# Edge products in two 64-row tiles of TensorE, a second PSUM bank for gathered rows, and x loaded once per class

## The edit

Four things are changed. The edge products are cut into two tiles of 64 rows of TensorE (`r`), each half as wide and each with its own PSUM banks, two groups deep (`PRES`) where it was three. `far_x` has two banks, used in turn. `x` is no longer loaded a second time for `x_be`: each class, once be is added, lies in one of five buffers `xb`, from which it goes to `x_parts` and is stored to `x_be`, row by row of 64 floats. The order of the first two turns is changed accordingly: a table of the far tiles is made one group later, the first edge loads come ahead of the load of `dst`, and only the first group's rows are added during setup.

```diff
-            pe.wait_ge(rows_added, TURN * turn + q + 1)
+            s, u = q % SLOTS, q % PRES
+            pe.wait_ge(rows_added, TURN * turn + q + SLOTS + 1 - PRES)
...
             for h in range(HALVES):
-                w = QUARTERS * D
-                mm = nc.tensor.matmul(pre[:, s, h * w:(h + 1) * w], edge[:, s, h * P:(h + 1) * P], We_diag[:],
-                                      start=be_in_rows, stop=(be_in_rows or h == HALVES - 1))
+                for r in range(ROW_TILES):
+                    mm = nc.tensor.matmul(pre[:, r, u, h * RT_W:(h + 1) * RT_W],
+                                          edge[r * RT:(r + 1) * RT, s, h * P:(h + 1) * P],
+                                          We_diag[r * RT:(r + 1) * RT, :],
+                                          start=be_in_rows, stop=(be_in_rows or h == HALVES - 1))
...
-        def sp_load_raw(sp, i):
-            if i >= 2:
-                sp.wait_ge(x_be_stored[i % 2], 16 * (i // 2))
-            sp.dma_start(xb_part[i % 2], x_raw_parts[i]).then_inc(raw_loaded[i % 2], 16)
-        def dve_add_be(dve, i):
-            dve.wait_ge(raw_loaded[i % 2], 16 * (i // 2 + 1))
-            part = xb_part[i % 2].rearrange("p (r f) -> p r f", f=D)
-            nc.vector.tensor_tensor(part, part, be_all[0:XB_P].unsqueeze(1).to_broadcast((XB_P, XB_ROWS, D)),
-                                    ALU.add).then_inc(be_added, 1)
-        def sp_store_x_be(sp, i):
-            sp.wait_ge(be_added, i + 1)
-            sp.dma_start(x_be_parts[i], xb_part[i % 2]).then_inc(x_be_stored[i % 2], 16)
+        def sp_store_x_be(sp, k):
+            sp.wait_ge(class_added, k + 1)
+            done = x_be_stored[k % XB_BUFFERS]
+            if k < FULL:
+                to = x_be[k * CLASS:(k + 1) * CLASS].rearrange("(b p) f -> p b f", p=P)
+                sp.dma_start(to, xb[k % XB_BUFFERS]).then_inc(done, 16)
...
         def dve_class_add(dve, k):
             dve.wait_ge(class_loaded[k % 2], 16 * (k // 2 + 1))
+            if k >= XB_BUFFERS:
+                dve.wait_ge(rest_made, k - XB_BUFFERS + 1)
+                dve.wait_ge(x_be_stored[k % XB_BUFFERS], stored_by(k - XB_BUFFERS))
...
-            buffer = HOT_BUFFER[FAR_ITEMS.index((q, t))]
+            nth = FAR_ITEMS.index((q, t))
+            buffer, bank = HOT_BUFFER[nth], nth % 2
             pe.wait_ge(far_hot_ready, i + 2)
-            pe.wait_ge(far_masked, i + 1)
+            pe.wait_ge(far_masked, i + (2 if nth == 0 else 1))
...
-                sp.dma_start(rel[:], dst).then_inc(dst_loaded, 16)
                 for s in range(SLOTS):
                     sp.dma_start(edge[:, s, :], edges[s]).then_inc(edge_loaded[s], 16)
+                sp.dma_start(rel[:], dst).then_inc(dst_loaded, 16)
...
-                    sp_src_rows(sp, 0)
-                    sp_load_raw(sp, 0)
-                    sp_load_raw(sp, 1)
                     for q in range(TURN):
-                        if q < 4:
-                            sp_src_rows(sp, q + 1)
-                        if q == 4:
+                        for k in range(*CLASSES_AT[q]):
+                            sp_store_x_be(sp, k)
+                        if q < len(TABLES):
+                            sp_src_rows(sp, q)
+                        else:
                             sp_store_keys(sp)
-                        if q < XB_PARTS:
-                            sp_store_x_be(sp, q)
-                        if q + 2 < XB_PARTS:
-                            sp_load_raw(sp, q + 2)
                         sp_index(sp, 1, q, far=False)
                         sp_edge(sp, *at(1, q, 1))
...
-                for q in range(SLOTS):
-                    dve_rows(dve, 0, q, far=False)
+                dve_rows(dve, 0, 0, far=False)      # earlier, ahead of the wait for dst_loaded
...
                     for q in range(TURN):
                         group(0, q)
-                        first, after = CLASSES_AT[q]
-                        for k in range(first, after):
-                            dve_class_add(dve, k)
-                            if k > first:
-                                dve_rest(dve, k - 1)
-                        dve_rest(dve, after - 1)
-                        if q >= 1:
-                            dve_add_be(dve, q - 1)
-                        if q >= 2:
-                            dve_table(dve, q - 2)
+                        if q:
+                            for k in range(*CLASSES_AT[q - 1]):
+                                dve_rest(dve, k)
+                        for k in range(*CLASSES_AT[q]):
+                            dve_class_add(dve, k)
+                        if q >= 3:
+                            dve_table(dve, q - 3)
```

More of the change, by code:

```diff
@@ L55 @@
 HALVES = TG // QUARTERS
+ROW_TILES = 2
+RT = P // ROW_TILES
+RT_QUARTERS = QUARTERS // ROW_TILES
+RT_W = RT_QUARTERS * D
+PRES = 2
 FAR_TURN = 2
@@ L82 @@
 CLASSES_AT = [(0, 2), (2, 4), (4, 6), (6, 8), (8, 10), (10, NCLASSES)]
[L83 to L86, removed]
+XB_BUFFERS = 5
 WIN = 64
@@ L100 @@
 NW = NPAD // GWIN
+assert TURN % PRES == 0 and TG == HALVES * QUARTERS
 assert LEFT_TURNS >= 2 and SLOTS == 3 and FAR_TURN < TURNS_PER_CHUNK and NPAD % GWIN == 0 and CN % 2 == 0
@@ L146, in build @@
         src_rows = spare[:, 0:P * TG].bitcast(I32).rearrange("p (e t) -> p e t", t=TG)
-        xb_part = [spare[0:XB_P, P * TG + i * XB_ROWS * D:P * TG + (i + 1) * XB_ROWS * D] for i in range(2)]
+        xb = [spare[:, P * TG + i * CX:P * TG + (i + 1) * CX].rearrange("p (b f) -> p b f", f=D)
+              for i in range(XB_BUFFERS)]
         far_mask = sb("far_mask", [P, NFAR_ALL, CB], BF16)
@@ L152, in build @@
         x_be = nc.dram_tensor("x_be", (N, D), F32, kind="Internal").ap()
-        x_be_parts = x_be.rearrange("(p i r) f -> i p (r f)", p=XB_P, i=XB_PARTS)
-        x_raw_parts = x.rearrange("(p i r) f -> i p (r f)", p=XB_P, i=XB_PARTS)
         const = sb("const", [P, 3 + GWIN + NG + NCLASSES])
@@ L160, in build @@
         class_node = const[:, 3 + GWIN + NG:]
-        We_diag = sb("We_diag", [P, QUARTERS * D])
+        We_diag = sb("We_diag", [P, RT_W])
         be_all = sb("be_all", [P, D])
@@ L189, in build @@
         rstd = sb("rstd", [P, 2, BLOCKS])
-        pre = psum("pre", [P, SLOTS, 512])
+        pre = psum("pre", [P, ROW_TILES, PRES, HALVES * RT_W])
         win = psum("win", [P, 512])
-        far_x = psum("far_x", [P, 512])
+        far_x = psum("far_x", [P, 2, 512])
         dve_const = psum("dve_const", [P, WIN + NCLASSES])
@@ L204, in build @@
         class_added = sem("class_added")
-        raw_loaded, be_added, x_be_stored = (
-            [sem("raw_loaded0"), sem("raw_loaded1")], sem("be_added"), [sem("x_be_stored0"), sem("x_be_stored1")])
+        x_be_stored = [sem(f"x_be_stored{i}") for i in range(XB_BUFFERS)]
         first_loaded = sem("first_loaded")
@@ L282, in pe_sums, with by_row_tile @@
         def pe_sums(pe, turn, q, be_in_rows):
-            s = q % SLOTS
-            pe.wait_ge(rows_added, TURN * turn + q + 1)
+            s, u = q % SLOTS, q % PRES
+            pe.wait_ge(rows_added, TURN * turn + q + SLOTS + 1 - PRES)
             if not be_in_rows:
-                nc.tensor.matmul(pre[:, s, :], ones_b[:], be_group[:], start=True, stop=False)
+                for r in range(ROW_TILES):
+                    nc.tensor.matmul(pre[:, r, u, :], ones_b[:], be_group[:, 0:HALVES * RT_QUARTERS, :],
+                                     start=True, stop=False)
             pe.wait_ge(edge_loaded[s], 16 * filled(turn, q))
             for h in range(HALVES):
-                w = QUARTERS * D
-                mm = nc.tensor.matmul(pre[:, s, h * w:(h + 1) * w], edge[:, s, h * P:(h + 1) * P], We_diag[:],
-                                      start=be_in_rows, stop=(be_in_rows or h == HALVES - 1))
+                for r in range(ROW_TILES):
+                    mm = nc.tensor.matmul(pre[:, r, u, h * RT_W:(h + 1) * RT_W],
+                                          edge[r * RT:(r + 1) * RT, s, h * P:(h + 1) * P],
+                                          We_diag[r * RT:(r + 1) * RT, :],
+                                          start=be_in_rows, stop=(be_in_rows or h == HALVES - 1))
             mm.then_inc(pre_ready, 1)
+        def by_row_tile(ap):
+            return ap.rearrange("p (h r x) -> p h r x", h=HALVES, r=ROW_TILES)
         def dve_rows(dve, turn, q, far, last=False):
@@ L301, in dve_rows @@
                 dve.wait_ge(far_row_ready, far_index(turn, q, TG - 1) + 2)
-            dve.wait_ge(pre_ready, g + 1 + SLOTS)
-            nc.vector.tensor_tensor(msg[:, s, :], pre[:, s, :], rows[:, s, :], ALU.add).then_inc(rows_added, 1)
+            dve.wait_ge(pre_ready, g + 1 + SLOTS + (0 if last else PRES - 1))
+            nc.vector.tensor_tensor(by_row_tile(msg[:, s, :]),
+                                    pre[:, :, q % PRES, :].rearrange("p r (h x) -> p h r x", h=HALVES),
```

(93 more changed lines are left out.)

## The computation

```python
src, dst = (edge_index[0], edge_index[1])
msg = jax.nn.relu(x[src] + edge_attr @ We + be)
aggr = jax.ops.segment_sum(msg, dst, num_segments=x.shape[0])
h = (1.0 + eps_gin) * x + aggr
h = jax.nn.relu(h @ W1 + b1) @ W2 + b2
h = jnp.where(h >= 0, h, NEG_SLOPE * h)
mu = jnp.mean(h, axis=-1, keepdims=True)
var = jnp.mean((h - mu) ** 2, axis=-1, keepdims=True)
h = (h - mu) / jnp.sqrt(var + LN_EPS) * gamma + beta
x = _layernorm(x + h, axis=-1)
```

## The kernel as it stood

| | before |
|---|---|
| time, median of 3 runs | 3544.81 us (3542.68 to 3544.86) |
| profiled execution: time, span | 3541.99 us, 3540.1 us |
| PE busy | 3319.8 us (94%), of it `far_x` products 2615.0 us (L583), edge products 436.1 us (L291) |
| POOL busy | 2634.2 us (74%), of it 2672 gathers from `x_be` 2535.5 us, 949 ns each |
| DVE busy | 2180.4 us (62%) |
| granted clock of PE, mean | 0.978 of full speed |

### Its profile

How to read it: one execution, slowest core, us unless ns; L and a number is a source line. 1 busy time by engine, 2 the same in 40 slices (tenths; PEclk the granted TensorE clock), 3 DMA queues, 4 the chain that set the end, 5 groups by cost and what they waited for, 6 DMA issues and landing times.

```text
span 3540.1 us, 61849 instructions
## 1 busy us (share of the span) xinstructions
PE 3319.8 (94%) x19713; PEld 2646.7 (75%) x19713; DVE 2180.4 (62%) x2869; ACT 342.0 (10%) x526; POOL 2634.2 (74%) x2772
## 2 busy tenths in 40 slices
PE   2499999999999999999999999999999999999997
PEld 1277777777777777777777777777777777777775
DVE  5455656656666666666656656556556556666655
ACT  1001101001001001001001001001011011011001
POOL 5677777777777777777777777777777777777775
PEclk6699999999999999999999999999999999999998
DMA  5322222222222222222222222222222222222221
GB/s 165 101 51 52 54 53 51 55 52 51 55 52 53 53 52 55 50 51 57 51 51 57 51 51 54 52 55 51 53 55 53 51 55 53 50 53 54 51 54 41
DMA packets 280328, 199.46 MB, mean 56 GB/s; under 512 B 118394, under 2 KB 232257, under 8 KB 280042
## 3 DMA queue, kind: packets, MB, share of 16 engines
q0 software_dynamic: 88576, 90.88, 12.1%
q1 hardware_dynamic: 184984, 95.03, 10.3%
q10 hardware_dynamic: 6738, 13.16, 1.3%
HBM read 192.16 MB, written 6.64 MB: 56 GB/s over the span
## 4 chain that ended last, share of the span: by engine, by line
PE 48%; DMA 16%; POOL 11%; DVE 11%; issue 11%; DVEq 2%; SPq 1%; ACT 0%; POOLq 0%; ACTq 0%
PE far_x L583 38%; POOL rows L248 11%; DMA rows<-x_be,index 7%; DMA index<-src_groups 6%; PE pre L291 6%; PE win L313 3%; DVE wide_hot L593 3%; DVE far_hot L571 2%; DVE msg L303 2%; PE far_x L585 1%; DVEq L334 1%; DMA x_be<-wide_hot 1%; PE ps_node L355 1%; DMA wide_hot<-x_rows 1%; DVE y L405 0%
## 5 line engine op out<-in xcount | busy, mean ns | idle before, releaser
L248 POOL DMA_INDIRECT rows<-x_be,index x2672 | 2535.5, 949 | 814.4 <-issue 767.8
L583 PE MATMUL far_x<-x_parts,far_hot 128*128 128x512 f32 x10920 | 2615.0, 395 | 25.4 <-DVE wide_hot L593 24.8
L583 PEld LDWEIGHTS far_x<-x_parts,far_hot 128*128 128x128 f32 x10920 | 2020.1, 188 | 467.2 <-issue 41.0
L593 DVE TENSOR_TENSOR wide_hot<-far_x,far_mask 128x512 f32<-128x512 f32 x455 | 313.9, 690 | 909.4 <-PE far_x L585 876.9
L571 DVE TENSOR_TENSOR far_hot<-far_key,dve_const 128x1664 fp32r<-128x1664 int32 x455 | 855.0, 1879 | 0.1
L320 ACT ACTIVATE msg<-msg 128x512 f32<-128x512 f32 x403 | 254.4, 631 | 2692.9 <-DVE msg L303 2690.6
L291 PE MATMUL pre<-We_diag,edge 128*128 128x256 f32 x1612 | 436.1, 394 | 72.3 <-DVE msg L303 59.5
L303 DVE TENSOR_TENSOR msg<-pre,rows 128x512 f32<-128x512 f32 x403 | 276.2, 685 | 293.7 <-DMA rows<-x_be,index 249.6
L291 PEld LDWEIGHTS pre<-We_diag,edge 128*128 128x128 f32 x1612 | 282.1, 193 | 142.6 <-issue 49.0
L313 PEld LDWEIGHTS win<-onehot,msg 128*64 128x64 f32 x6448 | 225.3, 140 | 159.3 <-issue 159.3
L599 DVE TENSOR_REDUCE rows<-wide_hot 128x64 f32<-128x512 f32 x455 | 312.4, 687 | 27.8
(11 more groups left out here) (75 smaller groups left out, 300.8 us busy)
## 6 DMA issues: line engine op xcount, KB each, us to landing
edge<-edge_groups SPq DMA_DIRECT2D x403, 128.0 KB
rows<-x_be,index POOLq DMA_INDIRECT x2672
far_key<-far_keys SPq DMA_DIRECT2D x455, 64.0 KB
index<-src_groups SPq DMA_DIRECT2D x403, 4.0 KB
x_class<-x_classes ACTq DMA_DIRECT2D x13, 256.0 KB, 2.9
hT<-x_T ACTq DMA_DIRECT2D x2, 1568.0 KB, 14.5
xc<-x_chunks ACTq DMA_DIRECT2D x14, 224.0 KB, 2.7
out<-y ACTq DMA_DIRECT2D x14, 224.0 KB, 2.3
```

The lines of the kernel that those rows point to most:

```text
L248: pool.indirect_dma_start(out=rows[:, s, t * D:(t + 1) * D], out_offset=None, in_=of, in_offset=bass.IndirectOffsetOnAxis(ap=index[:, s, t ...
L583: nc.tensor.matmul(far_x[:], far_hot[:, buffer, k, :], x_parts[:, part, k * CX:(k + 1) * CX], start=(k == 0 and part == 0), stop=False)
L593: nc.vector.tensor_tensor(far_picked[:], class_blocks(far_x[:], CB), far_mask[:, bass.ds(far_table_row(turn, q, t), 1), :].to_broadcast((P ...
```

## Measured

Faster: a run takes 1.1% less time than it did.

The changed kernel takes 3504.98 us (median; 3503.32 to 3506.68) where the kernel before takes 3543.93 us (3542.68 to 3544.86): ratio 0.989, 95% interval 0.9873 to 0.9907, 39 us less. The forecast was the right way but too small: 3522 us, and its range ended at 3509 us.

What follows compares the result with a forecast made beforehand. The prediction took POOL's unresting gathers as the bound, with about 37 us of stops in the first two turns, 15 kept: 3544.8 - 22 = 3522 us, 8 times in 10 between 3509 and 3540 us.

Steps and rivals of the forecast that it cites:

- POOL is the bound, not the busiest engine: Steady part: PE is busy 977.85 of 1000 us, but POOL's 798 gathers with their gaps fill about 997 us.
- The gain lies in POOL's stops in the first two turns: First two turns: POOL's stops beyond the usual gap total about 37 us, of which 15 us stay.
- the congested start: Start of the kernel: its congestion stays after the change, about 5 us.
- What ended the second and third stop: First two turns: stops of 7.96 and 6.83 us follow DVE, which stood 7.82 and 8.12 us waiting for reloads of x.
- The price of what the change adds: First two turns: a late index load and last classes waiting for row stores, some 5 us each, within the 15 kept.
- an index load behind a later table: SP's list: SP waits in order for tables made one group later, so an index load may come some 5 us late.
- classes waiting for row-wise stores: First two turns: the last classes wait some 5 us for stores of 256-byte rows.
- I count nothing: PE: halved edge products, at best 218 of 436.1 us, and the second far_x bank only idle PE more; gain nothing.
- The rival of the prediction: First two turns: row-wise stores hold up index loads and gathers; stops 50 us, not 37, about 3558 us; slower 0.10.

## Afterwards

### Why the prediction found the place but not the size

The main cause of the 39 us: in the first two turns GpSimd (POOL), which sets the end, no longer stands still behind a lap of waits in SyncE's (SP's) list. With only the new order of these turns and the single load of x, and everything on TensorE (PE) as before, the kernel took 3513.8 us beside 3544.1, 30.3 us less. PE's clock was not the cause: with PE's changes alone it was granted at 1.00 from 40 to 80 us, where before it was 0.50, and the stops stayed.

- **POOL is the bound, not the busiest engine: right.** PE was busy 977.85 of 1000 us and POOL only 757 by its own instructions, but 798 gathers of 0.949 us with a gap of 0.30 us fill 997 us. With PE's changes alone (two 64-row tiles, second bank) the kernel took 3536.8 us, only 7.4 us less. In the changed kernel the edge products fell from 436.1 to 295.0 us in all, and PE's idle time ahead of them, mostly for VectorE (DVE), rose from 72.3 to 154.6 us.
- **The gain lies in POOL's stops in the first two turns: right.** Their sum beyond the usual gap of 0.30 us went from 34.7 to 4.5 us; the one left, near 38 us, is the congested start that the prediction kept at 5 us. The prediction had 37 us before the change, as it took a gather of 4.00 us at 38.46 for a stop.
- **What ended the second and third stop: half right.** The prediction put the first on a late index load and the next on DVE waiting for the reload. In the trace of the kernel before all three end 7.8 to 8.3 us after an index load that SP issued behind a reload of 625 KB. Both answers are ends of one lap: reload, add, store, wait for the store, next reload, 17 to 19 us for a group that costs POOL 10. With only the index load moved ahead in SP's list of the kernel before, stops of 8 to 10 us stayed, ended by DVE instead, and 6.4 us were won. The Trainium skill, page "DMA: Bandwidth & Descriptors", section "Queues, rings and completion order", states that each of SP and ACT has one ring per DMA engine and that descriptors are consumed in ring order. The trace agrees: a 4 KB index load behind a reload was served after some 8 us before the change, and after 9 to 11 us where the reload was put back.
- **The price of what the change adds was the first failed step.** The prediction kept 15 of 37 us: 5 for the start, 5 for an index load behind a later table, 5 for classes waiting for row-wise stores. The last two measured 0 for POOL. The index load in question is issued 12.9 us before POOL needs it, and the last class waited 1.84 us for its load and none for a store, with no stop of POOL behind it. A wait in SP's list was taken for a delay without asking how far ahead of its user it runs. The first gather from `x_be`, the copy of x that later turns gather from, came 32.2 us earlier, where the forecast was 22: 30.1 us of stops, and 2 us of shorter gathers in these turns.
- **"I count nothing" for PE's changes was the second.** They were worth 7.4 us in time alone (5.0 us between the first and the last gather from `x_be`). PE did not become the bound or cease to be it: gathers got shorter. In turns with node work a gather of 0.94 us took 1.1 to 1.3 us when it began while DVE still ran `y` times `rstd`, times gamma, plus beta or plus x; it was longer by what was left of that operation, less some 0.12 us. Before the change 46 of the intervals between gathers were over 1.35 us, after it 23; with the three operations with gamma, beta and x left out of the kernel before, 13. What the gathers of 1.00 us or more took beyond a short one adds up to 13.7, 7.7 and 4.9 us in these three kernels; the first difference is nearly all of the 6.2 us by which the stretch from the first to the last gather from `x_be` shrank. 3522 us less some 10 of the first step and 7 of this one is the measured 3505. The Trainium skill, "GPSIMD Engine Reference", section "Specifications", says that GpSimd's SBUF interfaces are shared with VectorE, with contention when a DVE instruction has two SBUF inputs. The trace agrees for these operations, 0.94 against 1.25 us.
- **How PE's changes lead to fewer of these meetings is only argued.** With them DVE waits more for gathers and less for PE's `far_x` (158 and 190 us of 1000, where it was 75 and 264), so its operations may fall at a steadier place beside POOL's. Two-tile products with a single `far_x` bank, in one execution, left PE busy 952 of 1000 us and brought about half of the shortening (10.5 us of extra length, between 13.7 before and 7.0 with both changes on PE); its time, 3544.9 us beside 3545.3, shows no gain, as all its gathers came 0.0025 us further apart than before, 6.7 us in all, with no cause found. The second bank without the tiles was not tried.
- **The rival of the prediction, row-wise stores that hold up index loads, did not come.** They can hold something up: with the second load of x put back beside them, DVE waited 4.7 and 3.9 us for such stores. The second load of x itself was the smaller part of the cost: put back so that each part waits only for the part before it, it took the changed kernel from 3505.0 to 3512.2 us. That the rest belongs to the waits of the lap follows by difference; the parts of the new order were not tried one by one.

### What to carry to other kernels

Find the engine whose gaps never vary, and count what its stops give back; most of the time saved on a busier engine turned into waits here. Then look whether its own instructions grow beside another engine's work: meeting it less often was worth 6 us here. Where a queue works its list in order, follow the lap (load, compute, store, wait, next load) and compare its length with the pace of the engine that it feeds; removing the lap together with its load gave 30 us here, where the load put back without the lap cost 7 and moving one other load ahead of it gave 6. For a new wait in such a list, look how long before its use the load behind it is issued before giving it a price.

### What was not expected of the hardware

An indirect DMA's instruction on POOL took 0.94 us alone. Where it began while DVE ran `y` times `rstd`, it was longer by what was left of that operation, less some 0.12 us. The same shows at its largest near 38 us: before the change a gather begun at 38.46, with 3.18 us left of DVE's operation on `hT`, took 4.00 us, and after it one begun at 38.02, with 1.18 us left, took 2.00 us. The lines before the change:

```profile
38.17 3.47 DVE L955 TENSOR_SCALAR hT<-hT,eps 64x6272 f32<-64x6272 f32 x1
38.46 4.00 POOL L248 DMA_INDIRECT rows<-x_rows,index  x1 [0.30 <-issue]
```

In the changed first turns a gather took up to 1.67 us (73.63 and 82.42) where DVE makes the second part of a class, `x_parts`. DVE's `far_hot`, `msg` and `onehot`, which read PSUM and one tile of SBUF, lengthened no gather that began beside them.

The two 64-row tiles took 0.72 us for the eight matmul instructions of a group where four on 128 rows took 1.03 us, both at full clock: 0.70 of the time, not half.
